# Regrouping one step of a two-layer graph attention kernel: operations moved on four engines, two jobs that trade a PSUM bank, one wait added

## The chip, the cores and the metric

The kernel runs on one core of one Trainium2 chip. The metric is device time in microseconds (us) from launch to end. The runs of a kernel are given as their median.

## The reference

There are 32 graphs of 256 nodes with 256 features. Two residual blocks follow each other, each a layer norm with a ReLU and an attention that is masked by the graph's adjacency.

```python
h = relu(layernorm(x))
x = x + L0(h, adj)      # layer norm (gamma, beta), 8 heads of 64, w_out, b_out
h = relu(layernorm(x))
x = x + L1(h, adj)      # 4 heads of 64, Wo, bo
# in both: softmax(where(mask, q @ k.T * 64**-0.5, very negative)) @ v, then the output product
```

All is fp32. The kernel makes its wide products from three passes over numbers that are split into a high and a low part (hi*hi, hi*lo, lo*hi).

## The kernel before

The graphs run through a pipeline of turns; `n` counts them from -2 to 34. A turn has two steps: the even step `S = 2n` and the odd step `S = 2n + 1`. A step handles three pairs of heads, that is six heads in the PSUM banks `head0` to `head5`. The odd step has pairs 1 to 3 of layer 0 of graph `n`; the even step has both pairs of layer 1 of graph `n - 2` and pair 0 of layer 0 of graph `n`.

In a step each engine runs a list that is written out by hand, and the engines meet through semaphores only.

- TensorE (PE): `attend` (probabilities times values of the step two before), `score` (the step's scores), then jobs, then `turn_probs` (transposes of the probabilities of the step before), then jobs.
- VectorE (DVE): `attended_low` (low parts of what `attend` left in banks `head4` and `head5`), `take_scores` (mask, scale and row minimum), `invert` (reciprocals of the sums), the layer norms, and the low part of each job's result.
- ScalarE (ACT): `attended_high` (high parts), `exps`, the copies out of PSUM for values (`v0`, `v1`) and turned probabilities (`copy_turned`), and the high part of each job.
- GpSimd (POOL): `normalize` (probabilities times the reciprocals, six a step), `scale0` and `scale1` (the reciprocal roots of the layer norms), and the bias additions.
- SyncE issues every load and store of a graph.

A job is one product or transpose with its own PSUM bank: `out0`, `out1` (output products), `v0`, `v1` (values; `v0` in two halves), `qk0`, `qk1` (queries and keys of one pair), `turn0`, `turn1` (transposes of the normed input `h0` of layer 0 and `h1` of layer 1). `JOBS` gives each its step of the turn, its bank and the shift from `n` to its graph. Banks 0 and 1 are the jobs' own; 2, 3 and 4 are `head0`, `head1` and `head2`. A job waits on PE until its bank's job before it was drained (`job_drained`).

The order around the change is this. On PE the odd step runs `attend`, `score`, `out0`, `v0` 1, `v1`, `turn_probs`, `turn1`, `qk0` 0, `qk1` 0, `qk1` 1. `score` of pair 2 and `out0` wait for the low parts of `attended` (`attn_low`, L560). `v1` has `out0`'s bank 0, which the DVE drains by making `x_mid` (L646). `turn1` needs `h1` (L611), which follows from `x_mid` by `norm1_moments` (L566, L570), POOL's `scale1` (L346, L349) and `norm1_apply` (L611). `qk1` needs `turn1`'s high part (ACT, L466) and low part (DVE, L630).

On the DVE the even step ends with `turn0`'s result `h0T` (L639) and its low part `h0_low` (L659), and the odd step begins with `attended_low`. `norm0_apply` (L596) stands ahead of `x_mid`. `make_mask0` (L668) stands ahead of `turn1`'s low part.

Of the kernel before, what the change touches and what calls it, by code (L numbers as in the profile page):

```python
# [20 lines left out]
def graph_attention(nc, x, adj, w0, wo0, w1, wo1, gamma, beta, bias0, bias1, out):  # L21
# [42 lines left out]
    def latest_step(S, q):  # L64
# [5 lines left out]
    JOBS = {  # L70
# [4 lines left out]
    }  # L75
    OWN = 2
    BANKS = OWN + 3
# [41 lines left out]
    with ExitStack() as ctx:  # L119
# [197 lines left out]
        def _(pool):  # L317
# [71 lines left out]
            for n in range(FIRST_TURN, LAST_TURN + 1):  # L389
                S = STEPS * n  # L390
                normalize(S, 0)
                normalize(S, 1)
                normalize(S, 2)
                if n == FIRST_TURN + 1:
                    weights_low(W0_V)
                scale0(n + 2)
                normalize(S, 3)
                normalize(S, 4)
                normalize(S, 5)
                if n == 0:  # L400
                    weights_low(WO0_ALL)
                add_bias0(n - 1)
                add_bias1(n - 2)
                S = STEPS * n + 1
                normalize(S, 0)
                normalize(S, 1)
                scale1(n - 1)
                normalize(S, 2)
                normalize(S, 3)
                normalize(S, 4)  # L410
                normalize(S, 5)
                if n == 0:
                    weights_low(W1_ALL)
                    weights_low(WO1_ALL)

        @block.scalar
        def _(act):
            act.dma_start(gamma_col[:, :], gamma).then_inc(gamma_beta_loaded, 16)
            act.dma_start(beta_col[:, :], beta).then_inc(gamma_beta_loaded, 16)

            def weights_high(part):
                raw, hi, _ = parts[part]
                act.wait_ge(w_loaded[part], 16 * K if part in W0_QK else 16)
                act.activation(hi, raw, ACT.Copy).then_inc(w_high, 1)

            def exps(S, h):
                if not pair_exists(S, h // 2):
                    return
                act.wait_ge(scores_taken, heads_to(S, h))
                for t in range(T):  # L430
                    head = probs[:, S % 2, h, t, :]
                    last = act.activation(head, head, ACT.Exp, bias=shift[:, S % 2, h, t:t + 1], scale=-1.0,  # L432
                                          accum_out=sums[:, S % 2, h, t:t + 1])
                last.then_inc(exps_written, 1)

            def copy_turned(S, h):
                if not pair_exists(S, h // 2):
                    return
                act.wait_ge(turned_done, heads_to(S, h))
                wait_if(act, attended_done, parts_to(S - 1, 1))  # L440
                act.activation(probsT[:, h, :, :], head_bank[h][:, :].rearrange("p (t n) -> p t n", t=T),  # L441
                               ACT.Copy).then_inc(probsT_written, 1)

            def attended_high(S, part):
                if not pair_exists(S, 2 * part):
                    return
                act.wait_ge(attended_done, parts_to(S, part))
                act.activation(attention_part(S, part, attn0_hi, attn1_hi), attended_part(part),  # L448
                               ACT.Copy).then_inc(attn_high, 1)

            def job(n, j):
                name, p = j
                b = bank_of(j)
                if not job_exists(n, j):
                    return
                if name == "turn0":
                    act.wait_ge(job_drained[b], drained(n, j))
                    act.activation(h0T_hi[:, (n + 1) % 2, :, :], h0T[:, :, :], ACT.Copy).then_inc(high_written, 1)
                    return
                act.wait_ge(job_done[b], filled(n, j))  # L460
                if name == "qk0":
                    act.activation(qk0_hi[:, p, :], jobs[b][:, :], ACT.Copy).then_inc(high_written, 1)  # L462
                elif name == "qk1":
                    act.activation(qk1_hi[:, p, :], jobs[b][:, :], ACT.Copy).then_inc(high_written, 1)
                elif name == "turn1":
                    act.activation(h1T_hi[:, :, :], jobs[b][:, :].rearrange("p (k n) -> p k n", k=K),  # L466
                                   ACT.Relu).then_inc(high_written, 1)
                elif name == "v0":
                    act.activation(values0[:, n % 2, p, :], jobs[b][:, :], ACT.Copy).then_inc(job_drained[b], 1)  # L469
                else:  # L470
                    act.activation(values1[:, :, :], jobs[b][:, :].rearrange("p (t c) -> p t c", t=T),
                                   ACT.Copy).then_inc(job_drained[b], 1)

            for n in range(FIRST_TURN, LAST_TURN + 1):
                S = STEPS * n
                if n == FIRST_TURN + 1:
                    for p in W0_QK:
                        weights_high(p)
                attended_high(S - 2, 0)
                attended_high(S - 2, 1)  # L480
                exps(S, 0)
                exps(S, 1)
                exps(S, 2)
                exps(S, 3)
                job(n, ("v0", 0))
                exps(S, 4)
                exps(S, 5)
                for h in range(HEADS):
                    copy_turned(S - 1, h)
                job(n, ("qk0", 1))  # L490
                job(n, ("qk0", 2))
                job(n, ("qk0", 3))
                job(n, ("turn0", 0))
                if n == FIRST_TURN + 1:
                    weights_high(W0_V)
                S = STEPS * n + 1
                attended_high(S - 2, 0)
                attended_high(S - 2, 1)
                exps(S, 0)
                exps(S, 1)  # L500
                exps(S, 2)
                exps(S, 3)
                exps(S, 4)
                job(n, ("v0", 1))
                exps(S, 5)
                job(n, ("v1", 0))
                for h in range(HEADS):
                    copy_turned(S - 1, h)
                job(n, ("turn1", 0))
                job(n, ("qk0", 0))  # L510
                if n == FIRST_TURN + 1:
                    weights_high(WO0_ALL)
                job(n, ("qk1", 0))
                job(n, ("qk1", 1))
                if n == 0:
                    weights_high(W1_ALL)
                    weights_high(WO1_ALL)

        @block.vector
        def _(dve):  # L520
# [158 lines left out]
            for n in range(FIRST_TURN, LAST_TURN + 1):  # L679
# [19 lines left out]
                if n == FIRST_TURN + 1:  # L699
                    weights_low(0)  # L700
                job(n, ("turn0", 0))
                h0_low(n)
                S = STEPS * n + 1
                attended_low(S - 2, 0)
                attended_low(S - 2, 1)
# [1 line left out]
                invert(S, 0)  # L707
                take_scores(S, (4, 5))
                invert(S, 1)
                if n != FIRST_TURN + 1:  # L710
                    norm0_apply(n + 2)
                job(n, ("out0", 0))
                norm1_moments(n)
                invert(S, 2)
                invert(S, 3)
                invert(S, 4)
                norm1_apply(n - 1)
                invert(S, 5)
                make_mask0(n + 1)
                job(n, ("turn1", 0))  # L720
                if n == FIRST_TURN + 1:
                    weights_low(1)
                    weights_low(2)
# [10 lines left out]
        def _(pe):  # L734
# [184 lines left out]
            for n in range(FIRST_TURN, LAST_TURN + 1):  # L919
                S = STEPS * n  # L920
                attend(S - 2)
                score(S)
                job(n, ("out1", 0))
                job(n, ("v0", 0))
                turn_probs(S - 1)
                job(n, ("qk0", 1))
                job(n, ("qk0", 2))
                job(n, ("qk0", 3))
                job(n, ("turn0", 0))
                if n == FIRST_TURN + 1:  # L930
                    warm(WARM[1])
                S = STEPS * n + 1
                attend(S - 2)
                score(S)
                job(n, ("out0", 0))
                job(n, ("v0", 1))
                job(n, ("v1", 0))
                turn_probs(S - 1)
                job(n, ("turn1", 0))
                job(n, ("qk0", 0))  # L940
                job(n, ("qk1", 0))
                job(n, ("qk1", 1))
# [32 lines left out]
```

## Time and profile before

| what | value |
|---|---|
| median of 3 runs | 1214.35 us (1212.49 to 1215.07) |
| the profiled execution's own time | 1215.73 us |
| its span, first to last instruction | 1214.0 us |
| PE busy | 1128.8 us (93%) |
| PE weight loads (PEld) busy | 988.5 us (81%) |
| DVE busy | 949.9 us (78%) |
| ACT busy | 828.6 us (68%) |
| POOL busy | 581.9 us (48%) |
| mean granted TensorE clock | 0.989 of 2.4 GHz |

The span is what the trace covers; the execution's own time has 1.7 us around it. Matmuls are pipelined: one of 256 columns has a duration of 0.28 us and the next begins 0.12 us after it, so that times on PE are best read from the start of one group to the start of the next. In a row of the timeline "x24" means that many instructions were merged, and a bracket at the end tells how long the engine sat idle before it and which instruction released it.

### The profile page before, as it was taken

To read this page: it belongs to the slowest core of one execution; us is meant where nothing else is said; L and a number is where in the kernel's file an instruction comes from. 1 tells how busy PE (TensorE), PEld (TensorE's weight loads), DVE (VectorE), ACT (ScalarE), POOL (GpSimd) and SP (SyncE) were. 2 spreads that over 40 slices of the span, in tenths; PEclk is the share of its full clock that TensorE was granted. 3 is DMA by queue.
4 is the path that set the end of the run, shared out by engine and by line. 5 is a ranking of instruction groups with operands and counts; after the bars stand their busy time and mean duration, and the time that the engine had idled before them with its cause. 6 is when DMAs were issued, how large, how long until landed. Compare 5 with 4: busy or idle time off the path is not lost.

```text
span 1214.0 us, 28810 instructions
## 1 busy us (share of the span) xinstructions
PE 1128.8 (93%) x9912; PEld 988.5 (81%) x9912; DVE 949.9 (78%) x3076; ACT 828.6 (68%) x2409; POOL 581.9 (48%) x654
## 2 busy tenths in 40 slices
PE   7889999999999999999999999999999999999986
PEld 6678888888888888888888888888888888888865
DVE  7678788888788888788888788888788888786633
ACT  3666676676676676676676676676676676677754
POOL 3544554444554444554444554444554444554432
PEclk8889999999999999999999999999999999999989
DMA  5000111001111001110001111001111001100000
GB/s 172 23 3 23 32 32 30 24 12 32 32 32 30 23 12 32 32 32 29 24 13 31 32 32 30 24 11 32 32 32 29 24 11 32 32 23 21 21 10 18
DMA packets 47758, 34.88 MB, mean 29 GB/s; under 512 B 19456, under 2 KB 46848, under 8 KB 47616
## 3 DMA queue, kind: packets, MB, share of 16 engines
q1 hardware_dynamic: 47328, 33.04, 9.5%
q8 instruction: 82, 1.34, 0.5%
q14 instruction: 60, 0.49, 0.1%
q10 hardware_dynamic: 288, 0.00, 0.0%
HBM read 24.64 MB, written 8.39 MB: 27 GB/s over the span
## 4 chain that ended last, share of the span: by engine, by line
PE 59%; DVE 19%; ACT 14%; issue 7%; DMA 0%; SPq 0%; POOL 0%; POOLq 0%; DVEq 0%; ACTq 0%
PE jobs L827 18%; PE head L761 13%; PE head L827 11%; PE head L796 9%; ACT probsT L441 8%; DVE probs L543 7%; PE head L819 6%; ACT probs L432 4%; DVE h L596 3%; DVE h1T_lo L630 2%; DVE x_mid L646 2%; DVE shift L543 1%; ACT h1T_hi L466 1%; DVE attn_lo L560 1%; PE head L908 1%
## 5 line engine op out<-in xcount | busy, mean ns | idle before, releaser
L339 POOL TENSOR_TENSOR probs<-probs,inverse 128x512 f32<-128x512 f32 x384 | 410.9, 1094 | 504.7 <-DVE inverse L554 504.7
L432 ACT ACTIVATE probs<-probs,shift 128x256 f32<-128x256 f32 x768 | 379.9, 497 | 122.4 <-DVE shift L543 122.4
L543 DVE CUSTOM_DVE_ANT_0 probs<-head,mask 128x256 f32<-128x256 f32 x768 | 273.1, 416 | 8.2 <-PE head L796 8.2
L441 ACT ACTIVATE probsT<-head 128x512 f32<-128x512 f32 x384 | 193.1, 604 | 0.8 <-PE head L819 0.8
L761 PE MATMUL head<-probsT,values 128*64 128x256 f32 x1536 | 182.9, 387 | 4.6 <-ACT probsT L441 3.8
L819 PE MATMUL head<-identity,probs 128*128 128x128 f32 x1536 | 179.2, 273 | 1.9 <-DVE shift L543 1.2
L819 PEld LDWEIGHTS head<-identity,probs 128*128 128x128 f32 x1536 | 170.5, 140 | 7.9 <-issue 1.9
L761 PEld LDWEIGHTS head<-probsT,values 128*64 128x64 f32 x1536 | 106.4, 138 | 61.0 <-issue 11.9
L796 PE MATMUL head<-qk_hi 64*128 64x256 f32 x768 | 120.4, 306 | 29.6 <-DVE attn_lo L560 24.0
L432 ACT ACTIVATION_READ_ACCUMULATOR probs<-probs,shift 128x1 f32 x768 | 144.3, 188 | 0.0
L796 PEld LDWEIGHTS head<-qk_hi 64*128 64x128 f32 x768 | 75.4, 187 | 59.9 <-issue 56.3
L827 PE MATMUL jobs<-weights_hi,attn_hi 128*128 128x256 f32 x384 | 114.2, 297 | 2.3 <-DVE attn_lo L560 2.3
L827 PE MATMUL jobs<-h0T_hi,weights_hi 128*128 128x256 f32 x384 | 114.3, 298 | 1.4 <-ACT values L469 1.4
L796 PE MATMUL head<-qk_lo,qk_hi 64*128 64x256 f32 x768 | 111.4, 281 | 0.0
L796 PE MATMUL head<-qk_hi,qk_lo 64*128 64x256 f32 x768 | 111.4, 281 | 0.0
L560 DVE TENSOR_TENSOR attn_lo<-head,attn_hi 128x256 fp32r<-128x256 f32 (+1 forms) x128 | 66.9, 551 | 54.5 <-ACT attn_hi L448 54.4
L827 PE MATMUL jobs<-h0T_hi,weights_lo 128*128 128x256 f32 x384 | 109.0, 284 | 0.0
L827 PE MATMUL jobs<-h0T_lo,weights_hi 128*128 128x256 f32 x384 | 108.7, 283 | 0.0
L827 PE MATMUL jobs<-weights_hi,attn_lo 128*128 128x256 f32 x384 | 107.2, 279 | 0.0
L827 PE MATMUL jobs<-weights_lo,attn_hi 128*128 128x256 f32 x384 | 107.1, 279 | 0.0
L622 DVE TENSOR_TENSOR qk_lo<-jobs,qk_hi 128x512 fp32r<-128x512 f32 x96 | 63.3, 687 | 47.6 <-ACT qk_hi L462 47.6
L448 ACT ACTIVATE attn_hi<-head 128x256 fp32r<-128x256 f32 (+1 forms) x128 | 58.9, 484 | 57.1 <-PE head L761 57.1
(83 smaller groups left out, 2677.1 us busy)
## 6 DMA issues: line engine op xcount, KB each, us to landing
x_in<-in_x SPq DMA_DIRECT2D x32, 256.0 KB, 3.5
x_again<-in_x SPq DMA_DIRECT2D x32, 256.0 KB, 2.8
out_x<-y SPq DMA_DIRECT2D x32, 256.0 KB, 3.0
adj<-in_adj SPq DMA_DIRECT2D x64, 64.0 KB, 2.5
weights<-in_w SPq DMA_DIRECT2D x8, 128.0 KB, 3.6
weights<-in_w SPq DMA_DIRECT2D x1, 768.0 KB, 8.1
weights<-in_w SPq DMA_DIRECT2D x1, 512.0 KB, 5.6
weights<-in_wo SPq DMA_DIRECT2D x1, 512.0 KB, 6.6
```

Source lines behind the costliest of these rows:

```text
L339: pool.tensor_tensor(head, head, inverse[:, S % 2, h, :].unsqueeze(2).to_broadcast([P, T, N]), ALU.mult).then_inc(probs_written, 1)
L432: last = act.activation(head, head, ACT.Exp, bias=shift[:, S % 2, h, t:t + 1], scale=-1.0, accum_out=sums[:, S % 2, h, t:t + 1])
L441: act.activation(probsT[:, h, :, :], head_bank[h][:, :].rearrange("p (t n) -> p t n", t=T), ACT.Copy).then_inc(probsT_written, 1)
L448: act.activation(attention_part(S, part, attn0_hi, attn1_hi), attended_part(part), ACT.Copy).then_inc(attn_high, 1)
L543: last = dve.tensor_tensor_reduce(out=probs[:, k, h, t, :], in0=head_bank[h][:, t * N:(t + 1) * N], in1=mask[:, t, :], scale=-SCALE, scala ...
L560: dve.tensor_tensor(attention_part(S, part, attn0_lo, attn1_lo), attended_part(part), attention_part(S, part, attn0_hi, attn1_hi).bitcast( ...
L596: last = dve.tensor_scalar(h0[:, t, :], relu_x[:, t, :], moments[:, 1, t, 0:1], ln_scale[:, 0, t:t + 1], ALU.subtract, ALU.mult)
L622: dve.tensor_tensor(qk0_lo[:, p, :], jobs[b][:, :], qk0_hi[:, p, :].bitcast(F32), ALU.subtract).then_inc(job_drained[b], 1)
L761: last = pe.matmul(attended[part][HEAD * e:HEAD * (e + 1), q % 2 * N:(q % 2 + 1) * N], v, probsT[:, 2 * q + e, t, :], start=(t == 0), stop ...
L796: last = pe.matmul(head_bank[2 * q + e][:, t * N:(t + 1) * N], a[rows, t * P:(t + 1) * P], k[rows, N:2 * N], start=(c == 0), stop=(c == 2))
L819: last = pe.transpose(head_bank[h][:, c * N + t * P:c * N + (t + 1) * P], probs[:, S % 2, h, t, c * P:(c + 1) * P], identity[:, :])
L827: last = pe.matmul(out_ap, a(c), b(c), start=(c == 0 and m == 0), stop=(c == chunks - 1 and m == 2))
```

## The change

Four things are changed in the turns; the first turns, which load the weights, keep the old order of `h0_low` and `norm0_apply`.

- PE: `v1` runs ahead of `turn_probs` directly behind `out0`, and `v0` 1 runs behind `turn1`. The two trade banks: `v1` has bank 1 and `v0` 1 has bank 0.
- DVE: `h0_low` moves from ahead of the odd step's `attended_low` to behind `norm1_moments`. `norm0_apply` moves from ahead of `x_mid` to behind `turn1`'s low part, and `make_mask0` stands behind it.
- ACT: `v1`'s copy takes the place of `v0` 1's ahead of `exps` 5. `turn1`'s high part moves between the fourth and the fifth `copy_turned`. `v0` 1's copy stands behind the sixth.
- POOL: in the odd step `normalize` of heads 2 to 5 waits until `h1` is written.

```diff
-        ("out0", 0): (1, 0, -1), ("v0", 1): (1, 1, 0), ("v1", 0): (1, 0, -2),
-        ("turn1", 0): (1, 2, -1), ("qk0", 0): (1, 1, 1), ("qk1", 0): (1, 3, -1), ("qk1", 1): (1, 4, -1),
+        ("out0", 0): (1, 0, -1), ("v1", 0): (1, 1, -2), ("turn1", 0): (1, 2, -1), ("v0", 1): (1, 0, 0),
+        ("qk0", 0): (1, 1, 1), ("qk1", 0): (1, 3, -1), ("qk1", 1): (1, 4, -1),
...
                 scale1(n - 1)
+
+                wait_if(pool, h1_written, clamp(n))
                 normalize(S, 2)
...
                 exps(S, 4)
+                job(n, ("v1", 0))
+                exps(S, 5)
+                for h in range(HEADS):
+                    if h == 4:
+                        job(n, ("turn1", 0))
+                    copy_turned(S - 1, h)
                 job(n, ("v0", 1))
-                exps(S, 5)
-                job(n, ("v1", 0))
-                for h in range(HEADS):
-                    copy_turned(S - 1, h)
-                job(n, ("turn1", 0))
                 job(n, ("qk0", 0))
...
                 job(n, ("turn0", 0))
-                h0_low(n)
+                if n == FIRST_TURN + 1:
+                    h0_low(n)
                 S = STEPS * n + 1
...
                 invert(S, 1)
-                if n != FIRST_TURN + 1:
-                    norm0_apply(n + 2)
                 job(n, ("out0", 0))
                 norm1_moments(n)
+                if n != FIRST_TURN + 1:
+                    h0_low(n)
                 invert(S, 2)
                 invert(S, 3)
                 invert(S, 4)
                 norm1_apply(n - 1)
                 invert(S, 5)
+                job(n, ("turn1", 0))
+                if n != FIRST_TURN + 1:
+                    norm0_apply(n + 2)
                 make_mask0(n + 1)
-                job(n, ("turn1", 0))
...
                 job(n, ("out0", 0))
-                job(n, ("v0", 1))
                 job(n, ("v1", 0))
                 turn_probs(S - 1)
                 job(n, ("turn1", 0))
+                job(n, ("v0", 1))
                 job(n, ("qk0", 0))
```

## Rows read from the trace of the kernel before

**Rows 1.** Windows: us, busy PE, PEld, DVE, ACT, POOL, clock; even step, ten turns

```profile
620.75:636.19 15.44, 15.44 (x144) 13.70 (x143) 12.56 (x48) 12.26 (x37) 5.03 (x8) 1.00 0.01 2
...
672.60:1036.60 364.00, 345.99 (x3081) 303.42 (x3080) 298.22 (x961) 256.24 (x751) 178.90 (x201) 1.00 0.10 27
```

**Rows 2.** Waits of the whole span: engine, line, releaser, us, times, longest

```profile
PE head L796 <- DVE attn_lo L560: 24.0, 29, 2.0
PE jobs L827 <- DVE x_mid L646: 23.8, 29, 0.9
```

**Rows 3.** Timeline of PE, one odd step, then the even step behind it

```profile
605.90 0.39 PE L827 MATMUL jobs<-weights_hi,attn_hi 128*128 128x256 f32 x1
...
608.83 0.40 PE L827 MATMUL jobs<-weights_hi,h0T_hi 128*128 128x512 f32 x1
...
611.22 0.36 PE L827 MATMUL jobs<-weights_hi,h1T_hi 128*128 128x256 f32 x1 [0.81 <-DVE x_mid L646]
...
612.74 2.78 PE L819 MATMUL head<-identity,probs 128*128 128x128 f32 x24
615.46 0.66 PE L908 MATMUL head<-identity,h 128*128 128x128 f32 x4
615.87 0.37 PE L827 MATMUL jobs<-h0T_hi,weights_hi 128*128 128x256 f32 x1
...
617.74 0.38 PE L827 MATMUL head<-h1T_hi,weights_hi 128*128 128x256 f32 x1 [0.21 <-DVE h1T_lo L630]
...
623.49 0.39 PE L796 MATMUL head<-qk_hi 64*128 64x256 f32 x2
...
625.83 0.39 PE L827 MATMUL jobs<-weights_hi,attn_hi 128*128 128x256 f32 x1
...
627.35 0.40 PE L827 MATMUL jobs<-weights_hi,h0T_hi 128*128 128x512 f32 x1
...
628.76 2.78 PE L819 MATMUL head<-identity,probs 128*128 128x128 f32 x24
631.30 0.36 PE L827 MATMUL jobs<-h0T_hi,weights_hi 128*128 128x256 f32 x1
```

**Rows 4.** Timeline of the DVE in the same odd step

```profile
602.45 1.46 DVE L659 TENSOR_TENSOR h0T_lo<-h0T,h0T_hi 128x512 fp32r<-128x512 f32 x1 [0.70 <-ACT h0T_hi L458]
603.84 1.01 DVE L560 TENSOR_TENSOR attn_lo<-head,attn_hi 128x512 fp32r<-128x512 f32 x2
...
609.04 1.44 DVE L596 TENSOR_SCALAR h<-relu_x,moments,ln_scale 128x256 f32<-128x256 f32 x2
610.40 0.68 DVE L646 TENSOR_TENSOR x_mid<-jobs,residual 128x512 f32<-128x512 f32 x1
...
613.24 2.17 DVE L611 TENSOR_SCALAR h<-x_mid,moments,ln_scale 128x256 f32<-128x256 f32 x2 [0.89 <-POOL ln_scale L349]
...
615.40 1.45 DVE L668 SCALAR_TENSOR_TENSOR mask<-adj,off_diagonal 128x512 bf16<-128x512 uint8 x1
```

**Rows 5.** Timeline of ACT in the same odd step

```profile
602.33 0.85 ACT L448 ACTIVATE attn_hi<-head 128x512 fp32r<-128x512 f32 x2
...
612.93 0.60 ACT L471 ACTIVATE values<-jobs 128x512 f32<-128x512 f32 x1 [0.87 <-PE jobs L827]
613.43 3.04 ACT L441 ACTIVATE probsT<-head 128x512 f32<-128x512 f32 x6
```

**Rows 6.** Timeline of POOL in the same odd step

```profile
612.23 0.20 POOL L346 TENSOR_TENSOR eps_term<-moments,eps_tile 128x2 f32<-128x2 f32 x1 [1.90 <-DVE moments L570]
...
613.17 4.58 POOL L339 TENSOR_TENSOR probs<-probs,inverse 128x512 f32<-128x512 f32 x4
```

**Rows 7.** Timeline, last turns: L611 with POOL idle, then POOL's L339

```profile
1186.79 0.73 DVE L611 TENSOR_SCALAR h<-x_mid,moments,ln_scale 128x256 f32<-128x256 f32 x2 [1.09 <-POOL ln_scale L349]
...
1200.17 4.03 POOL L339 TENSOR_TENSOR probs<-probs,inverse 128x512 f32<-128x512 f32 x4 [13.41 <-DVE inverse L554]
```

**Rows 8.** The line L659 after 1100 us: min/median/max ns, first and last start

```profile
L659 DVE TENSOR_TENSOR h0T_lo<-h0T,h0T_hi x1: 691/691/691, 1112.2 to 1112.2; 128x512 fp32r<-128x512 f32 x1
```

## The prediction

> **What bounds the kernel now.** I read the windows first. Ten turns take 364.00 us, 36.40 each, at a granted clock of 1.00 of 2.4 GHz, and PE is busy in 345.99 of them; no other engine reaches 304 [rows 1]. An even step of 15.44 us has PE busy in all of it [rows 1]: TensorE sets its length, and no change of order can shorten it. Since an odd step begins one turn before 636.19, at 599.79, it takes 20.96 us up to 620.75, and PE's idle time must lie there. The list of waits says for whom PE waits: above all low parts of the attended values (24.0 us in 29 times) and `x_mid` (23.8 in 29) [rows 2]. The timeline shows the places, and since a duration on PE covers the pipeline's tail, I price each as the distance from one group's start to the next's, against the same work without a wait in the even step [rows 3]:
>
> - `attend` and `score`, up to the output product: 605.90 - 599.79 = 6.11 us, against 625.83 - 620.75 = 5.08. Lost: 1.03.
> - `v0` 1 and the wait of `v1` for bank 0: 611.22 - 608.83 = 2.39, against 628.76 - 627.35 = 1.41. Lost: 0.98.
> - `turn_probs` and the wait for `h1`: 615.46 - 612.74 = 2.72, against 631.30 - 628.76 = 2.54. Lost: 0.18.
> - `qk0` 0 and the wait for `turn1`'s low part: 617.74 - 615.87 = 1.87, against half of the two `qk1` jobs, (620.75 - 617.74) / 2 = 1.50. Lost: 0.37.
>
> That is 2.56 us a turn: the change can win these and no more, and a turn cannot go under 33.84 us.
>
> **The order on PE.** No matmul is added or dropped. `v1` in bank 1 waits for the even step's `qk0` 2 alone, drained half a turn ago; the 0.98 goes. What hid nothing, `v0` 1, now lies between `turn1` and `qk0` 0: with 1.41 + 1.50 us instead of 1.50 between `turn1` and `qk1` the 0.37 goes too. It costs cover elsewhere: between `out0` and `turn1` PE has 1.52 + 2.54 us left (`v1`, 612.74 - 611.22, and `turn_probs`), where it had 1.41 more and the wait. So `h1` must come sooner.
>
> **The start of the odd step.** ACT has both high parts of the attended values at 602.33 + 0.85 = 603.18, but the DVE starts on the low ones only at 603.84, because `h0_low` sits ahead from 602.45 for 1.46 us [rows 4, 5]. With `h0_low` away they start when the first high part is there, about 602.9 (an estimate, two thirds into ACT's 0.85), and end 1.01 later, at 603.9 instead of 604.85. PE wants them at 604.1: `out0` can start at 605.90 - 1.03 = 604.87, and pair 2 is a third of a `score` of 625.83 - 623.49 = 2.34 us [rows 3], 0.78 ahead of it. Bounds: nothing left, or 0.1 us if the DVE starts only at 603.18. I take nothing. The scores on the DVE, and `exps` behind them, come 0.94 us sooner.
>
> **The chain to `h1`, which decides.** `x_mid` began at 610.40, behind `norm0_apply` at 609.04 [rows 4]. With that away and the scores 0.94 sooner, the DVE is free at 608.10; `out0`, from 604.87 for 608.83 - 605.90 = 2.93 us, ends by 608.0. So `x_mid` starts 2.30 us sooner. POOL's first part of `scale1` goes from 612.23 to 609.93 [rows 6], and `norm1_apply`, 1.01 us behind it, from 613.24 to 610.94 [rows 4]. It takes 2.17 us there, beside POOL's `normalize`; with POOL idle it takes 0.73 [rows 4, 7]. The new wait keeps `normalize` of heads 2 to 5 off until `h1` is written, so I take 0.73: `h1` at 611.67. PE's `turn_probs` runs from 604.87 + 2.93 + 1.52 = 609.32 to 611.86. No stall, by 0.2 us.
>
> `h0_low` is now in this chain, behind the moments, from about 609.8. Alone it takes 0.69 us [rows 8], beside POOL 1.46 [rows 4]. Three short reciprocals follow, so that the DVE could start `norm1_apply` at about 610.7 or 611.5, against 610.94 by POOL. And it overlaps POOL's small instructions of `scale1`, which start 0.1 us into it. POOL can be held by the DVE: four `normalize` took 4.58 us beside DVE work, and 4.03 alone [rows 6, 7], 0.55 over three DVE instructions that read only SBUF. Below, the hold costs nothing; above, all of `h0_low`'s 0.69 us, `h1` at 612.36 and PE stalled by 0.5. I take 0.18, a third of the 0.55: `h1` at 611.85, which with the semaphore leaves PE a stall of 0.1, against 0.18 before.
>
> The Trainium skill, "SBUF — State Buffer", section "Who interferes with whom", says that a DVE instruction with two SBUF inputs and a GpSimd instruction that reads SBUF exclude each other, and that whichever starts first holds the port for the whole instruction. The 2.17 against 0.73 us of `norm1_apply` agrees with an exclusion. By that rule `h0_low` (two SBUF inputs) would hold `scale1` to its own end; this is the first rival below.
>
> **What the moved work leaves behind.** POOL's four `normalize` would run from 611.9 to 616.5. Their reader, the even step's `turn_probs`, started at 628.76 and would start at 626.2: nearly 10 us of slack; nothing on POOL behind them is wanted sooner. ACT: its six copies began at 613.43, after an idle 0.87 for `v1` [rows 5]; now 0.94 sooner, without that idle time and without `v0` 1's drain (about 0.5) ahead, at 611.1. Four copies take 2.0 us, `turn1`'s high part 0.6, its low part 0.7 (as `x_mid`'s 0.68): done at 614.4. `qk1` 0 starts at 611.96 + 0.41 + 1.41 + 1.50 = 615.3. Slack 0.9; copies 5 and 6 and `v0` 1's drain are wanted by the next `attend`, at 618.3. The DVE then has `norm0_apply` beside POOL, up to 2.17 us, and `make_mask0`, 1.45 [rows 4], to 618.0, and three low parts of 0.7 to 620.1. The next low parts of attended values are due some 3 us into the even step, 621.3, and its first scores need `qk1` 0's behind `attend`, at 618.3 + 623.49 - 620.75 = 621.0. Hidden, with about 1 us to spare. SyncE's loads of the adjacency wait for `make_mask0`, but one is used a turn later. `h0T`'s low part is ready by 611, and `qk0` 0 starts at 613.8.
>
> **The sum.** 2.56 - 0.1 = 2.46 us a turn, 2.0 to 2.56 by the bounds. The waits occur 29 times, in the full turns; the first and last turns have one or another alone, 1 us together. 29 * 2.46 + 1 = 72 us. The profiled execution took 1215.73, 1.4 more than the median: 1143.4 for it, 1142 for the median.
>
> **Rivals.**
> - The rule of the port decides. `scale1` starts when `h0_low` ends, at 610.45 or, if POOL holds `h0_low` in turn, later; `norm1_apply` at 611.46 or more, `h1` at 612.2 to 612.4. PE stalls for 0.35 to 0.55 a turn; 2.0 to 2.2 are saved, 59 to 65 us: 1149 to 1155. For it: the order in which the two start, 609.8 before 609.93. Against it: POOL's small reads have no row beside such an instruction.
> - `norm1_apply` stays slow, because something other than `normalize` made it 2.17 us. Then `h1` comes at 613.1, PE stalls for 1.25, 1.3 a turn are saved: 1176. Against it: 0.73 with POOL idle.
> - The DVE's tail is late: with 1 us more than I count (each low part held up) the even step's scores begin to wait, and each further us costs one a turn. With 0.5 us of it 57 us are saved: 1157. For it: the DVE would be busy in some 29 of 33.9 us.
> - Slower than before: the new wait holds POOL's `normalize`, and through it the even step's `turn_probs`. That begins to cost when `h1` is written after 626.2 - 4.58 = 621.6, and to decide when it is 2.6 us later still; at 625 a turn takes 37.2 us, and the kernel 24 us more. For it: `h1` waits on four engines in a row. Against it: 10 us of slack.
>
> **How the numbers follow.** My forecast (2.3 to 2.56 a turn, 1139 to 1147) has 0.58, the port rule 0.22, slow `norm1_apply` 0.07, the DVE's tail 0.09, slower 0.04. The range 1135 to 1163 leaves out the slow cases and a rest at the low end, for stalls whose restart costs more than I priced. Measurement tells 0.2% from no change. Faster 0.94, no change 0.02 (between the last two cases), slower 0.04.
>
> **What the profile of the changed kernel would show.** Ten turns of some 339 us; PE's waits for `x_mid` and for the attended's low parts gone; a wait for `h1` of 0 to 0.2 us a turn, which becomes 0.35 or more by the first rival, with POOL's first instruction of `scale1` longer than 0.20; `norm1_apply` at 0.73 us a pair; even steps still of 15.4 us. I am wrong if an even step grows, if the clock leaves 1.00, or if `h1` comes more than 0.6 us behind the end of `turn_probs`.

## The result and the profile after

The changed kernel takes 1145.12 us (median of 4 runs, 1144.66 to 1145.49), against 1214.71 for the kernel before on the same chip: a ratio of 0.9428, 95% interval 0.9412 to 0.9444. The forecast was 1142, its range 1135 to 1163. The profiled execution took 1145.49 us, 70.2 less than the one shown before.

Windows of the profile after: one odd step, one even step, ten turns (us, busy us of PE, PEld, DVE, ACT and POOL, granted clock, DMA).

```profile
564.21:582.79 18.58, 18.53 (x168) 16.59 (x167) 15.07 (x50) 13.19 (x39) 12.23 (x13) 1.00 0.18 51
582.79:598.23 15.44, 15.44 (x143) 13.70 (x142) 12.53 (x48) 12.25 (x37) 5.03 (x8) 1.00 0.01 3
564.21:904.41 340.20, 340.10 (x3081) 303.74 (x3080) 274.81 (x961) 254.62 (x751) 172.58 (x201) 1.00 0.10 29
```

The even step is what it was, to the hundredth, and all of the gain lies in the odd one: 18.58 us where it had 20.96. Ten turns take 340.20 us for 364.00 [rows 1], 2.38 a turn; 29 turns give 69.0 us of the 70.2, and the first and last turns 1.2. PE is busy in all but 0.10 us of ten turns, at the same clock.

Two rows of the waits of the whole span:

```profile
PEld head L914 <- DVE h L614: 10.5, 31, 3.4
...
PE head L802 <- DVE attn_lo L563: 2.9, 2, 2.4
```

The 24.0 us for the attended's low parts fell to 2.9, in two waits within the first 200 us, and the wait for `x_mid` is no longer in the list [rows 2]. What is left in every full turn is a wait for `h1`, and there it does not show on PE's own rows: the weight load of the first transpose waits, while PE's pipeline still ends `turn_probs`. In the timeline of PE and its weight loads of the odd step:

```profile
564.21 2.81 PE L767 MATMUL head<-probsT,values 128*64 128x256 f32 x24
...
569.42 0.38 PE L833 MATMUL jobs<-weights_hi,attn_hi 128*128 128x256 f32 x1
...
573.69 2.78 PE L825 MATMUL head<-identity,probs 128*128 128x128 f32 x24
576.53 0.66 PE L914 MATMUL head<-identity,h 128*128 128x128 f32 x4
576.94 0.48 PE L833 MATMUL jobs<-weights_hi,h0T_hi 128*128 128x512 f32 x1
```

```profile
576.52 0.42 PEld L914 LDWEIGHTS head<-identity,h 128*128 128x128 f32 x4 [0.29 <-DVE h L614]
```

From the start of the step to `out0` 5.21 us are left of 6.11, 0.13 more than the even step needs [rows 3]. `out0` and `v1` together take 4.27 us. From `turn_probs` to `turn1` it is 2.84 where the prediction's 2.54 would do: 0.30 us of wait. That is one of two such turns in ten. In the other eight `out0` takes 2.93 us and the wait is 0.21 or 0.22, as in the next odd step, which begins at 598.23:

```profile
603.45 0.38 PE L833 MATMUL jobs<-weights_hi,attn_hi 128*128 128x256 f32 x1
...
606.38 0.28 PE L833 MATMUL jobs<-weights_hi,h1T_hi 128*128 128x256 f32 x1
...
607.82 2.79 PE L825 MATMUL head<-identity,probs 128*128 128x128 f32 x24
610.57 0.66 PE L914 MATMUL head<-identity,h 128*128 128x128 f32 x4
```

`turn1` starts at the same place in both, 12.32 and 12.34 us into the step: `h1` sets it. The DVE and POOL of the first one say where the wait comes from:

```profile
567.34 1.02 DVE L563 TENSOR_TENSOR attn_lo<-head,attn_hi 128x512 fp32r<-128x512 f32 x2 [1.18 <-ACT attn_hi L450]
...
572.55 0.67 DVE L649 TENSOR_TENSOR x_mid<-jobs,residual 128x512 f32<-128x512 f32 x1
...
574.21 0.66 DVE L662 TENSOR_TENSOR h0T_lo<-h0T,h0T_hi 128x512 fp32r<-128x512 f32 x1
...
575.74 0.73 DVE L614 TENSOR_SCALAR h<-x_mid,moments,ln_scale 128x256 f32<-128x256 f32 x2 [0.67 <-POOL ln_scale L349]
...
578.63 2.16 DVE L599 TENSOR_SCALAR h<-relu_x,moments,ln_scale 128x256 f32<-128x256 f32 x2
580.70 0.68 DVE L671 SCALAR_TENSOR_TENSOR mask<-adj,off_diagonal 128x512 bf16<-128x512 uint8 x1
```

```profile
567.75 1.28 POOL L386 TENSOR_TENSOR residual<-x_mid,bias_rows 128x512 f32<-128x512 f32 x1
...
574.37 0.55 POOL L346 TENSOR_TENSOR eps_term<-moments,eps_tile 128x2 f32<-128x2 f32 x1 [0.62 <-DVE moments L573]
...
576.55 4.08 POOL L339 TENSOR_TENSOR probs<-probs,inverse 128x512 f32<-128x512 f32 x4 [0.85 <-DVE h L614]
```

`norm1_apply` takes 0.73 us for 2.17 [rows 4], since `normalize` starts only at 576.55. `x_mid` starts 8.34 us into the step, where it started 10.61 in. But POOL's first instruction of `scale1`, on 128x2 elements, takes 0.55 us for 0.20 [rows 6], because `h0_low` began 0.16 us ahead of it.

### The profile page after: what moved, and what is told of

Same layout as the page of the kernel before. It is cut to its first block, busy times and chain, and to the rows that moved or that the text cites. A ratio compares the mean times of both kernels' runs of the same rounds, so it can differ in the third digit from the quotient of the medians.

```text
span 1143.8 us, 28844 instructions
## 1 busy us (share of the span) xinstructions
PE 1112.1 (97%) x9912; PEld 989.2 (86%) x9912; DVE 879.3 (77%) x3076; ACT 824.6 (72%) x2409; POOL 564.4 (49%) x654
## 4 chain that ended last, share of the span: by engine, by line
PE 80%; DVE 7%; ACT 7%; issue 3%; POOL 1%; DMA 1%; SPq 0%; POOLq 0%; DVEq 0%; ACTq 0%
PE jobs L833 30%; PE head L767 14%; PE head L825 12%; PE head L833 11%; PE head L802 11%; ACT probs L434 4%; PE head L914 3%; DVE probs L546 2%; ACT probsT L443 2%; DVE qk_lo L625 1%; DVE stats L569 1%; DVE attn_lo L563 1%; DVE h0T L642 1%; DMA adj<-in_adj 1%; DVE shift L546 0%
## 5 line engine op out<-in xcount | busy, mean ns | idle before, releaser
L339 POOL TENSOR_TENSOR probs<-probs,inverse 128x512 f32<-128x512 f32 x384 | 393.7, 1050 | 485.4 <-DVE inverse L557 459.1
L443 ACT ACTIVATE probsT<-head 128x512 f32<-128x512 f32 x384 | 195.5, 591 | 1.8 <-PE head L825 1.7
L825 PE MATMUL head<-identity,probs 128*128 128x128 f32 x1536 | 181.5, 275 | 3.4 <-POOL probs L339 2.0
L833 PE MATMUL jobs<-h0T_hi,weights_hi 128*128 128x256 f32 x384 | 110.7, 288 | 0.0
```

The source lines that it names most:

```text
L339: pool.tensor_tensor(head, head, inverse[:, S % 2, h, :].unsqueeze(2).to_broadcast([P, T, N]), ALU.mult).then_inc(probs_written, 1)
L825: last = pe.transpose(head_bank[h][:, c * N + t * P:c * N + (t + 1) * P], probs[:, S % 2, h, t, c * P:(c + 1) * P], identity[:, :])
L833: last = pe.matmul(out_ap, a(c), b(c), start=(c == 0 and m == 0), stop=(c == chunks - 1 and m == 2))
```

## Experiments

Each kernel is the changed one, or the one before, with the lines shown. Line numbers differ by a few between kernels. The last two kernels ran four times, the others once; the kernel before, run beside them, lay between 1212.01 and 1220.01 us.

**The two halves.** The first kernel has the changed lists of the DVE and POOL with `JOBS`, PE and ACT as before; the second has the reverse.

```diff
# the changed kernel, with JOBS, PE and ACT of before:
-                job(n, ("v1", 0))
-                turn_probs(S - 1)
-                job(n, ("turn1", 0))
-                job(n, ("v0", 1))
+                job(n, ("v0", 1))
+                job(n, ("v1", 0))
+                turn_probs(S - 1)
+                job(n, ("turn1", 0))
...
# and the reverse: the kernel before, with JOBS, PE and ACT of the changed one
```

> Only the DVE's and POOL's half of the change; PE, ACT and the banks as before. Theory A, that the gain comes from the early x_mid and h1: the attended's low parts are early, x_mid is ready before v0 1 ends, so that v1 waits for nothing, and h1 is ready before turn_probs ends. One wait is left, for turn1's low part, because ACT makes turn1's high part behind six copies again and only qk0 0 covers it: 0.8 to 0.9 us a turn. A turn of 34.5 us, 1159 us in all (1154 to 1165). Theory B, that PE's new order and the traded bank bring the gain: PE still waits for x_mid, and the time stays above 1185 us.

1157.35 us. Its timeline of PE has one wait in a turn, its list of waits the sum:

```profile
583.39 0.36 PE L832 MATMUL jobs<-h0T_hi,weights_hi 128*128 128x256 f32 x1
...
585.45 0.38 PE L832 MATMUL head<-h1T_hi,weights_hi 128*128 128x256 f32 x1 [0.39 <-DVE h1T_lo L632]
```

```profile
PE head L832 <- DVE h1T_lo L632: 15.0, 31, 1.8
...
PE jobs L832 <- DVE x_mid L648: 0.9, 1, 0.9
```

The wait for `x_mid` is gone although `v1` still shares `out0`'s bank: the DVE drains the bank before `v0` 1 is through. The wait for `turn1`'s low part is the expected one, but shorter: from `qk0` 0 to `qk1` it is 2.06 us where 1.50 would do, 0.56 for the expected 0.8 to 0.9.

> Only PE's and ACT's half and the traded banks; DVE and POOL as before. Theory A: h1 is as late as before, PE reaches turn1 2.7 us ahead of it and waits there, and v0 1, which now follows, comes on top: the odd step grows by some 1.0 us, 29 turns by 30, 1245 us (1225 to 1255), slower than before. Theory B: v1 waits for nothing, and 1165 to 1190 us.

1250.62 us, 36.5 slower than the kernel before. Timeline of PE, and the waits of the whole span:

```profile
594.63 0.66 PE L909 MATMUL head<-identity,h 128*128 128x128 f32 x4 [2.50 <-DVE h L612]
```

```profile
PE head L909 <- DVE h L612: 75.8, 32, 5.6
PE head L797 <- DVE attn_lo L561: 24.4, 29, 2.4
```

`v1` waits for nothing, PE comes to `turn1` sooner, finds no `h1`, and the work that used to cover that wait now lies behind it. PE's half alone loses 36.5 us and on top of the other half it gains 12.2 (1157.35 to 1145.12). Theory B is out.

**The wait on POOL.**

```diff
                 scale1(n - 1)
-
-                wait_if(pool, h1_written, clamp(n))
                 normalize(S, 2)
```

> The changed kernel without POOL's new wait. Theory A: norm1_apply runs beside normalize again, 2.17 instead of 0.73 us, h1 comes 1.44 us later, PE's wait for it grows from 0.3 to 1.7 us a turn: 29 * 1.44 = 42 us more, 1187 us (1175 to 1190). Rival: the order on the DVE alone gives the early h1, and the wait is worth nothing: 1145 us, with norm1_apply still at 0.73.

1187.4 us. The DVE's, then POOL's timeline, and PE's wait:

```profile
560.47 2.16 DVE L612 TENSOR_SCALAR h<-x_mid,moments,ln_scale 128x256 f32<-128x256 f32 x2 [0.67 <-POOL ln_scale L349]
```

```profile
560.39 4.13 POOL L339 TENSOR_TENSOR probs<-probs,inverse 128x512 f32<-128x512 f32 x4
```

```profile
PE head L912 <- DVE h L612: 47.6, 32, 4.6
```

One added wait, on the engine that is busy least, is worth 42.3 us of the 69.6. `normalize` starts 0.08 us ahead of `norm1_apply`, which then takes 2.16 us instead of 0.73.

The next kernel puts the same wait off much further, until the odd step's last job is drained.

```diff
-                wait_if(pool, h1_written, clamp(n))
+                wait_if(pool, job_drained[bank_of(("qk1", 1))], drained(n, ("qk1", 1)))
```

> The changed kernel with POOL's wait put off further: normalize of heads 2 to 5 waits until the low part of qk1 1, the odd step's last job, is written, some 8 us behind h1. If POOL has the slack that the prediction gave it (its reader, the even step's turn_probs, comes 10 us behind the end of normalize), the four end some 2 us ahead of turn_probs, and the time stays within 1143 to 1147 us; norm0_apply, which then has no company, takes 0.73 instead of 2.16 us, hidden. Rival (slower): the wait reaches turn_probs, and each us beyond the slack costs one a turn, 29 us and more.

1145.26 us: no change. In its timelines `normalize` starts 8.6 us after POOL fell idle, and `norm0_apply`, now alone, is fast:

```profile
584.08 4.04 POOL L339 TENSOR_TENSOR probs<-probs,inverse 128x512 f32<-128x512 f32 x4 [8.59 <-DVE qk_lo L629]
```

```profile
578.41 0.73 DVE L599 TENSOR_SCALAR h<-relu_x,moments,ln_scale 128x256 f32<-128x256 f32 x2
```

So POOL's `normalize` can come 7.7 us later at no cost (8.59 us idle for 0.85), of the nearly 10 us of slack in the prediction, and 1.43 us a turn less of DVE time is worth nothing where the DVE is not waited for.

**The moves on the DVE, one undone at a time.** First `h0_low`, then `norm0_apply`.

```diff
-                if n == FIRST_TURN + 1:
-                    h0_low(n)
+                h0_low(n)
                 S = STEPS * n + 1
...
                 norm1_moments(n)
-                if n != FIRST_TURN + 1:
-                    h0_low(n)
```

> The changed kernel with h0_low ahead of the odd step's attended_low again. Theory A: PE's wait for the attended's low parts returns, 0.9 us a turn more, and the whole chain to h1 moves with it; POOL's scale1 is no longer held (0.20 instead of 0.55 us), so that the wait for h1 falls by 0.2: 0.7 us a turn, 20 us more, 1165 us (1160 to 1172). Rival: x_mid and h1 alone matter, and the early start of the scores brings nothing: 1145 us or less.

1165.09 us, with the old wait back:

```profile
PE head L799 <- DVE attn_lo L563: 24.5, 29, 2.4
```

```diff
                 invert(S, 1)
+                if n != FIRST_TURN + 1:
+                    norm0_apply(n + 2)
                 job(n, ("out0", 0))
...
                 job(n, ("turn1", 0))
-                if n != FIRST_TURN + 1:
-                    norm0_apply(n + 2)
                 make_mask0(n + 1)
```

> The changed kernel with norm0_apply ahead of x_mid again. Theory A: x_mid comes 1.44 us later, h1 as much, and PE waits 1.7 instead of 0.3 us at turn1: 42 us more, 1187 us (1180 to 1192). Rival: x_mid has slack since v1 no longer waits for it: 1145 us.

1185.08 us. PE's wait:

```profile
PE head L914 <- DVE h L614: 42.8, 30, 4.5
```

Undoing `norm0_apply`'s move alone costs 40.0 us, through `h1`; `h0_low`'s costs 20.0, through the start of the scores. The rivals, by which one of the two was idle, are out.

The three losses (42.3, 40.0 and 20.0) make 102.3 us, more than the whole gain of 69.6. PE's and ACT's half alone, which is the changed kernel with all three undone and `make_mask0` put back too, loses 105.5 (1250.62 against 1145.12): with PE's new order in place, leaving out the other engines' part costs more than the whole change wins. Neither the place of `make_mask0` nor the traded banks apart from PE's order were tried by themselves.

**`turn1`'s place on ACT.**

```diff
                 for h in range(HEADS):
-                    if h == 4:
-                        job(n, ("turn1", 0))
                     copy_turned(S - 1, h)
+                job(n, ("turn1", 0))
                 job(n, ("v0", 1))
```

> The changed kernel with turn1's high part behind all six copies on ACT. In the changed kernel turn1's low part ended at 578.7 and qk1 0 started at 579.8; two copies more put the low part off by 0.95 us, to 579.65, so that PE waits for at most 0.1 us a turn: 1145 to 1148 us. Rival: qk1's start hangs on it, 1.0 us a turn, 1170 us and more.

1144.98 us: this part of the change is worth nothing here. In the DVE's timeline the low part now ends at 579.98, and PE, whose `qk1` 0 begins at 580.15, still does not wait for it:

```profile
579.29 0.69 DVE L632 SCALAR_TENSOR_TENSOR h1T_lo<-head,h1T_hi 128x512 fp32r<-128x512 f32 x1 [2.44 <-ACT h1T_hi L468]
```

```profile
580.15 0.28 PE L832 MATMUL head<-h1T_hi,weights_hi 128*128 128x256 f32 x1
```

**What is left.** `h0_low` moves out of the chain to `h1`:

```diff
                 norm1_moments(n)
-                if n != FIRST_TURN + 1:
-                    h0_low(n)
...
                 norm1_apply(n - 1)
                 invert(S, 5)
+                if n != FIRST_TURN + 1:
+                    h0_low(n)
```

> The changed kernel with h0_low behind norm1_apply and the last reciprocal instead of behind the moments. If h0_low holds POOL's first instruction of scale1 (0.55 instead of 0.20 us), that instruction takes 0.20 again, h1 comes 0.35 us sooner, and PE's wait for h1 falls from 0.30 us to 0.1 or less a turn: 6 to 9 us less, 1136 to 1139 us. h0_low then runs beside normalize and takes 1.46 us, hidden in the DVE's idle time ahead of turn1's low part. Rival: the 0.55 us has another cause, or the late low part of h0T makes qk0 0 wait: 1145 us or more.

1139.86 us (4 runs, 1138.58 to 1141.16; ratio to the kernel before 0.9381, 0.9363 to 0.9399). POOL's and the DVE's timelines:

```profile
571.85 0.20 POOL L346 TENSOR_TENSOR eps_term<-moments,eps_tile 128x2 f32<-128x2 f32 x1 [0.64 <-DVE moments L573]
...
573.67 4.53 POOL L339 TENSOR_TENSOR probs<-probs,inverse 128x512 f32<-128x512 f32 x4 [0.85 <-DVE h L614]
```

```profile
572.86 0.73 DVE L614 TENSOR_SCALAR h<-x_mid,moments,ln_scale 128x256 f32<-128x256 f32 x2 [0.89 <-POOL ln_scale L349]
573.51 0.16 DVE L557 RECIPROCAL inverse<-sums 128x2 f32<-128x2 f32 x1
573.59 0.67 DVE L662 TENSOR_TENSOR h0T_lo<-h0T,h0T_hi 128x512 fp32r<-128x512 f32 x1
```

The first instruction of `scale1` is back at 0.20 us: `h0_low` was what held it. The gain is 5.3 us, a little under the 6 to 9 expected: where nothing waits, `turn_probs` takes 2.62 us ahead of `turn1` (the rows of the next kernel) and not the 2.54 that the wait was measured against. One expectation missed: `h0_low` beside `normalize` was to take 1.46 us and takes 0.67. It starts at 573.59, `normalize` at 573.67, and now the four `normalize` are the longer ones, 4.53 us for 4.08.

Last, the 0.13 us ahead of `out0`. ACT made `turn0`'s high part first, which nobody wants early once `h0_low` comes late.

```diff
# in addition to the kernel above, on ACT:
-                job(n, ("turn0", 0))
                 if n == FIRST_TURN + 1:
+                    job(n, ("turn0", 0))
                     weights_high(W0_V)
                 S = STEPS * n + 1
                 attended_high(S - 2, 0)
                 attended_high(S - 2, 1)
+                if n != FIRST_TURN + 1:
+                    job(n, ("turn0", 0))
```

> As the kernel with h0_low behind norm1_apply (1139.9 us), and on ACT the high parts of the odd step's attended values ahead of turn0's high part, which nobody wants early now. The wait of 0.14 us ahead of pair 2's scores goes, from the start of the step to out0 5.08 us: 29 * 0.14 = 4 us less, 1136 us (1134 to 1138). Rival: the high parts wait for PE's attend and cannot start sooner, or turn0's high part is late for h0_low: 1140 us or more.

1136.66 us (4 runs, 1134.86 to 1137.36; ratio 0.9345, 0.9318 to 0.9372), faster than both kernels. Timeline of PE; then ten turns of this kernel and of the one above:

```profile
558.58 2.81 PE L769 MATMUL head<-probsT,values 128*64 128x256 f32 x24
563.66 0.39 PE L835 MATMUL jobs<-weights_hi,attn_hi 128*128 128x256 f32 x1
...
566.60 0.28 PE L835 MATMUL jobs<-weights_hi,h1T_hi 128*128 128x256 f32 x1
...
568.04 2.79 PE L827 MATMUL head<-identity,probs 128*128 128x128 f32 x24
570.66 0.60 PE L916 MATMUL head<-identity,h 128*128 128x128 f32 x4
...
576.86 2.81 PE L769 MATMUL head<-probsT,values 128*64 128x256 f32 x24
```

```profile
558.58:895.72 337.14, 337.14 (x3082) 303.32 (x3081) 276.89 (x961) 256.45 (x751) 173.89 (x201) 1.00 0.11 29
```

```profile
561.66:899.83 338.17, 338.17 (x3081) 303.79 (x3081) 274.98 (x961) 254.70 (x751) 173.60 (x201) 1.00 0.10 29
```

The start of the step takes the 5.08 us of the even step, and the odd step 18.28 where the changed kernel has 18.58. The intervals of the last two ratios overlap a little; the traces tell the two kernels apart, 0.10 us a turn or 3.0 us in 29 turns, for the 3.2 between their medians. PE is busy in all of both windows.

## Why the prediction was right, and where it was off

- **The bound and the places held.** PE sets the even step, the odd step's waits were the main thing to win, and the turn came down by 2.38 us of a forecast 2.46. 29 * (2.46 - 2.38) = 2.3 us is most of the 3 us between 1142 and 1145. The floor of 33.84 us a turn did not hold: the last kernel takes 33.71 (337.14 for ten). Some groups were priced behind a wait, `v1` at 1.52 us, and it takes 1.44 there.
- **The chain to `h1`, which was to decide, decided.** `x_mid` was put 2.30 us sooner and came 2.27 sooner (10.61 to 8.34 us into the step); `norm1_apply` at 0.73 was exact. The runs that make `h1` late again, without POOL's wait or with `norm0_apply` ahead of `x_mid`, lose 42.3 and 40.0 us, where the same sums gave 42 for each.
- **The term that was mis-sized is the hold of `scale1` by `h0_low`.** I took 0.18 us, a third of what four long `normalize` had lost to three DVE instructions. It is 0.35: `h0_low` starts first, and POOL's instruction ends 0.05 us behind it (574.92 against 574.87). That is the mechanism of the first rival, to which I gave 0.22. The Trainium skill, "SBUF — State Buffer", section "Who interferes with whom", says that whoever starts first holds the port for the whole instruction. This trace agrees: `h0_low` is 0.16 us ahead, and POOL's instruction takes 0.55 us for 0.20. The run without POOL's wait agrees in part: `normalize`, 0.08 us ahead, holds `norm1_apply`, 2.16 us for 0.73, but the four `normalize` lose only 0.10 us to it (4.13 for 4.03), less than the 0.73 us that its two instructions take alone. How the two share the port in such a series is not shown.
- **Why the time is not the rival's 1149 to 1155.** The rival let `scale1` begin at `h0_low`'s end and take its full 0.20 us from there, which put `h1` 12.4 us into the step at the earliest. The held instruction needed only 0.05 us more, and `h1` came 12.26 us into the step.
- **PE's own price of `out0` and `v1` was a little too high, and it did not matter.** I took 2.93 + 1.52 us. Most turns take 2.93 + 1.44, the turn shown first 4.27. The 1.52 stood behind a wait, and so held a restart; why `out0` takes 2.84 us in two turns of ten is not shown. Since `turn1` hangs on `h1`, a PE that comes sooner waits longer (0.30 us for 0.21) and wins nothing.
- **The start of the odd step** kept 0.13 us. I took none and had 0.1 as the bound. The last kernel shows that it hung on ACT's order.
- **The rest of the difference.** `turn1` starts 12.32 us into the step for 12.17 in my sum, 0.15 late: 0.17 from the hold and 0.03 from `x_mid`, less 0.05 because PE follows `h1` after 0.06 us and not 0.11. The 0.13 at the start lies within this, since PE waits for `h1` all the same. From `turn1` to the end of the step it is 6.26 us for 6.33. Together that is the 0.08 us by which the turn missed.
- **The covers held.** The DVE's tail was priced too high: `make_mask0` takes 0.68 us, not 1.45, since `normalize` is over by then. POOL's slack of nearly 10 us stood another 7.7 us of delay. For ACT's place of `turn1` I counted a slack of 0.9 us; two copies ahead of it used that up without a loss.
- **The slower rival did not come**, but a slower kernel was near: half of the change by itself costs 36.5 us.

## What to carry to other kernels

Price a reordering as one chain to the operand that the bound engine wants next, not as a list of waits: here PE's new order was worth 12 us, or -36, depending on whether the other engines' order brought `h1` in time. Instructions on GpSimd and VectorE that both read SBUF can hold each other up (0.20 to 0.55 us and 0.73 to 2.16 us here): before putting one into a short chain, look what runs on the other engine then, and which of the two starts first. And a wait on an engine with slack can be the cheapest way to speed up an instruction elsewhere.

## What the runs showed of the hardware

- A GpSimd instruction on 128x2 elements took 0.55 us instead of 0.20 when a VectorE subtraction of two SBUF operands (128x512, 0.66 us) had begun 0.16 us ahead of it. The held instruction is the short one: being small did not save it.
- Two VectorE instructions of 128x256 took 2.16 us beside a series of `normalize`, and 0.73 alone. The loss falls mostly on VectorE: the four `normalize` took 4.13 us there, and 4.03 alone [rows 7].
- PE's rows showed no wait for `h1` in the full turns; the weight load's row did, 0.29 us in the turn shown first. A wait of 2.50 us (PE's and ACT's half alone) did show on PE's row. So a short wait can be missing from PE's list of waits, and is found on the weight load's row or by the distance between the starts of two groups.
